# Two self-attention stages and an expert stage with another order of matmuls, copies and banks

**Profiler page.** The page is one execution under the profiler, slowest core; times in us unless marked ns, Lnnn a source line. Parts: engine busy times, 40 slices in busy tenths (PEclk is TensorE's granted clock), DMA queues, the critical chain, the costliest instruction groups (busy, mean ns, idle before and its releaser), DMA issues.

```text
span 309.9 us, 10289 instructions
## 1 busy us (share of the span) xinstructions
PE 287.6 (93%) x4335; PEld 185.8 (60%) x4335; DVE 224.5 (72%) x366; ACT 208.1 (67%) x438; POOL 70.2 (23%) x137
## 2 busy tenths in 40 slices
PE   7945999999999999899889899999999999999996
PEld 6533666767666664444645576666766765445665
DVE  4953889999999983561538999999999852633562
ACT  4746689898998977425432798989889895242340
POOL 6694410010101003520000775010010120200021
PEclk9995999999999999999999999999999999999999
DMA  7974414533222450433100026422222000000000
GB/s 248 411 241 117 157 54 153 182 105 86 74 78 81 154 193 2 161 99 106 45 2 0 3 78 204 147 84 70 84 63 83 25 3 2 2 0 3 0 2 17
DMA packets 10898, 28.06 MB, mean 91 GB/s; under 512 B 2241, under 2 KB 3329, under 8 KB 10466
## 3 DMA queue, kind: packets, MB, share of 16 engines
q1 hardware_dynamic: 10776, 27.16, 26.7%
q10 hardware_dynamic: 74, 0.20, 0.2%
HBM read 20.74 MB, written 6.62 MB: 88 GB/s over the span
## 4 chain that ended last, share of the span: by engine, by line
PE 72%; DVE 16%; DMA 3%; ACT 3%; POOL 2%; issue 2%; ACTq 0%; DVEq 0%; POOLq 0%
PE bank L1043 70%; DVE mx L819 10%; DMA kpair<-k_first_rows 2%; DMA k_first_rows<-kparts 1%; ACT probs L545 1%; DVE kparts L789 1%; DVE k_rest L786 1%; DVE s_neg L874 1%; PE bank L1335 1%; POOL m_rows L427 1%; POOL y L368 1%; PE bank L1299 1%; DVE negm L826 1%; ACTq L276 0%; POOL m_rows L429 0%
## 5 line engine op out<-in xcount | busy, mean ns | idle before, releaser
L819 DVE TENSOR_REDUCE mx<-bank 128x2 f32<-128x1024 f32 x128 | 153.0, 1222 | 18.0 <-PE bank L1043 14.6
L545 ACT ACTIVATE probs<-bank 128x512 f32<-128x512 f32 x256 | 139.3, 595 | 20.2 <-PE bank L1043 16.1
L1043 PE MATMUL bank<-q_exp,kpair 64*128 64x128 bf16 x1024 | 84.7, 218 | 1.9 <-ACT probs L545 1.2
L1043 PE MATMUL bank<-probs,v_all 128*9 128x128 f32 x2048 | 80.3, 274 | 1.1 <-ACT probs L545 1.0
L1043 PE MATMUL bank<-kpair,q_rows 64*128 64x512 bf16 x256 | 73.7, 387 | 7.4 <-DMA kpair<-k_first_rows 6.9
L1043 PEld LDWEIGHTS bank<-q_exp,kpair 64*128 64x128 bf16 x1024 | 55.3, 94 | 31.6 <-issue 12.7
L1043 PEld LDWEIGHTS bank<-probs,v_all 128*9 128x9 f32 x2048 | 43.2, 90 | 16.7 <-ACT probs L545 4.0
L427 POOL CAST m_rows<-negm 128x2 bf16<-128x2 f32 x32 | 6.9, 217 | 145.5 <-DVE negm L826 145.5
L1043 PEld LDWEIGHTS bank<-kpair,q_rows 64*128 64x128 bf16 x256 | 22.7, 93 | 9.2 <-issue 7.3
L482 ACT ACTIVATE v_all<-bank 128x512 f32<-128x512 f32 (+1 forms) x20 | 10.5, 538 | 14.2 <-PE bank L1043 14.2
L1043 PE MATMUL bank<-selq,ident_b 128*128 128x512 bf16 x81 | 19.9, 379 | 0.0
(11 more groups left out here) (218 smaller groups left out, 343.4 us busy)
## 6 DMA issues: line engine op xcount, KB each, us to landing
k_scratch<-kparts SPq DMA_DIRECT2D x24, 256.0 KB, 3.0
kpair<-k_scratch SPq DMA_DIRECT2D x62, 96.0 KB
kpair<-k_scratch SPq DMA_DIRECT2D x62, 64.0 KB
ctxT_s<-in_ctxT SPq DMA_DIRECT2D x4, 512.0 KB, 5.6
mask_s<-in_mask SPq DMA_DIRECT2D x2, 1024.0 KB, 10.0
kpair<-k_scratch SPq DMA_DIRECT2D x62, 32.0 KB
wM<-in_packM SPq DMA_DIRECT2D x1, 1728.0 KB, 7.1
wB<-in_packB SPq DMA_DIRECT2D x1, 599.0 KB, 5.8
```

The lines of the kernel that those rows point to most:

```text
L545: act.activation(probs[:, j % 4, :], bank[:, 4 + j % 2, :], ACT.Exp).then_inc(S("exp_done"), 1)
L819: V.tensor_reduce(mx[n % 2][:, w, :], bank[:, 2 * (w % 2):2 * (w % 2) + 2, :], AX.X, ALU.max) \
L1043: return T.matmul(out_, lhsT=lhsT, rhs=rhs, start=start, stop=stop, **kw)
```

**Old kernel.**

- median of three runs: 310.92 us
- the profiled execution's own time: 311.81 us
- span of its profile: 309.9 us
- TensorE matmuls busy: 287.6 us (93%)
- VectorE busy: 224.5 us (72%)
- ScalarE busy: 208.1 us (67%)
- GpSimd busy: 70.2 us (23%)
- chain that ended last: PE 72%, DVE 16%, DMA 3%, ACT 3%, POOL 2%, issue 2%
- granted clock of TensorE, mean: 0.989 of full speed

**Reference program.**

```python
def _L1_attn_ref(encodings, attn_w, attn_b, out_w, out_b):
    ...
    mask = jnp.arange(n)[:, None] <= jnp.arange(n)[None, :]
    scores = jnp.einsum('bhki,bhqi->bhkq', k, q) / math.sqrt(HEAD)
    scores = jnp.where(mask, scores, NEG_INF)
    probs = jax.nn.softmax(scores, axis=2)
    combined = jnp.einsum('bhkq,bhkl->bhql', probs, v)
    out = combined.transpose(0, 2, 1, 3).reshape(b, n, HIDDEN)
    return out @ out_w.T + out_b
...
def _moe_forward(...):
    tidx, tw = _route(x, router_weight, e_bias)
    g = jnp.einsum('th,eih->tei', x, gate_w)
    u = jnp.einsum('th,eih->tei', x, up_w)
    h = jax.nn.silu(g) * u
    yo = jnp.einsum('tei,ehi->teh', h, down_w)
    combine = jnp.zeros((T, E), tw.dtype).at[jnp.arange(T)[:, None], tidx].add(tw)
    routed = jnp.einsum('te,teh->th', combine, yo)
    shared = _mlp(hidden_states.reshape(-1, H), sh_gate_w, sh_up_w, sh_down_w)
    return (routed + shared).reshape(orig_shape)
...
x = x + _L0_xattn_ref(_layernorm(x), ctx_1024, ...)
x = x + _L0_attn_ref(_layernorm(x), ...)
x = x + _L0_ffn_ref(_layernorm(x), ...)
x = x + _L1_xattn_ref(_layernorm(x), ctx_1024, ctx_1024, ...)
x = x + _L1_attn_ref(_layernorm(x), ...)
x = x + _L1_ffn_ref(_layernorm(x), ...)
```

**Change tried.** In both self-attention stages all subtractions of the second batch come ahead of all values, and the mask of the turned scores is a function of its own (`later`) that TensorE runs before it waits for the turned operands. VectorE copies the first batch's sums, where ScalarE did; ScalarE keeps the second batch's. In the second layer each batch is transposed, copied, projected, added and given its statistics by itself, and filler is shorter and stands elsewhere. In the expert stage eight of nine blocks get a bank of their own and run before the routing weights are waited for; the weights are spread in one row of four, GpSimd takes two blocks where it took four, VectorE six, and the shared block's down projection comes first.

```diff
--- before.py
+++ after.py
@@ -250,10 +250,10 @@
             return v.rearrange("p j (g r) -> p g j r", r=32)[:, :, :, 0]
 
         def r_bank(k):
-            return 6 if k % 2 else 7
+            return (5, 6, 3, 2)[k]
 
         def f_bank(f):
-            return (3, 4, 5, 6, 1, 2, 3, 4, 5)[f]
+            return (3, 4, 5, 6, 1, 2, 7, 0, 4)[f]
 
         def k_bank(l, c):
             return K1_BANK[c] if l else 4 + c
@@ -462,9 +462,9 @@
             bias_v(1)
             norm("n5")
 
-            for f in range(FB // 2):
+            for f in range(2):
                 pool.wait_ge(S("f_inner"), f + 1)
-                pool.wait_ge(S("f_weight"), f // 2 + 1)
+                pool.wait_ge(S("f_weight"), 1)
                 pool.tensor_tensor(f_h[:, f, :], f_h[:, f, :], f_c[:, f, :], ALU.mult).then_inc(S("f_scaled"), 1)
 
 
@@ -614,7 +614,7 @@
 
                 def flat(b):
                     act.wait_ge(S("pv_self"), 8 * l + 4 * b + 4)
-                    copy(o_flat[:, b, :], bank[:, PV_BANK[b], :]).then_inc(S("o_flat"), 1)
+                    copy(o_flat[:, b, :], bank[:, PV_BANK[b], :]).then_inc(S("o_flat2"), 1)
 
                 act.wait_ge(S("oT_p"), l + 1)
                 copy(oT[:, P:2 * P], bank[:, 4, 0:P]).then_inc(S("oT"), 1)
@@ -632,7 +632,6 @@
                     exp_fill(0)
                 for g in range(4):
                     exp_group(0, g)
-                flat(0)
                 if l:
                     exp_fill(1)
                 for g in range(4):
@@ -641,8 +640,9 @@
                 if l == 0:
                     prep_v(1, 1)
                 if l:
-                    act.wait_ge(S("attT_p"), 1)
-                    copy(attT[:, :], bank[:, 3, 0:256]).then_inc(S("attT"), 1)
+                    for b in range(B):
+                        act.wait_ge(S("attT_p"), b + 1)
+                        copy(attT[:, b * P:(b + 1) * P], bank[:, (3, 6)[b], 0:P]).then_inc(S("attT"), 1)
 
 
             act.wait_ge(S("in_R"), 16)
@@ -690,20 +690,13 @@
                 act.wait_ge(S("f_done"), f + 1)
                 act.activation(f_t[:, f, :], bank[:, f_bank(f), 0:256], ACT.Silu).then_inc(S("f_silu"), 1)
 
-            for f in range(6):
+            for f in range(8):
                 silu(f)
             act.wait_ge(S("combT_p"), 1)
-            copy(combT[:, :], bank[0:PARTS * E, 0, 256:512]).then_inc(S("combT"), 1)
-            def weight(k):
-                act.wait_ge(S("rep_done"), k + 1)
-                copy(f_c[:, 2 * k:2 * k + 2, :], bank[:, r_bank(k), :].rearrange("p (i t) -> p i t", i=2)) \
-                    .then_inc(S("f_weight"), 1)
-
-            weight(0)
-            silu(6)
-            silu(7)
-            weight(1)
+            copy(combT[:, :], bank[0:PARTS * E, 3, 0:256]).then_inc(S("combT"), 1)
             silu(8)
+            act.wait_ge(S("rep_done"), 1)
+            copy(f_c[:, 0:2, :], bank[:, r_bank(0), :].rearrange("p (i t) -> p i t", i=2)).then_inc(S("f_weight"), 1)
 
 
         @block.vector
@@ -915,6 +908,8 @@
                 if within:
                     dve.wait_ge(S("norm_xn"), rows_of(ph, 1))
                     within()
+                dve.wait_ge(S("pv_self"), 8 * l + 4)
+                V.tensor_copy(o_flat[:, 0, :], bank[:, PV_BANK[0], :]).then_inc(S("o_flat"), 1)
                 finish(0)
                 dve.wait_ge(S("att"), 2 * l + 1)
                 if l == 0:
@@ -926,9 +921,10 @@
                     link(V.tensor_tensor(x[:, 1, :], att[:, 1, :], x[:, 1, :], ALU.add))
                     stats(1)
                 else:
-                    dve.wait_ge(S("att_out"), 1)
-                    link(V.tensor_tensor(x[:, :, :], bank[:, 4, 0:256].rearrange("p (b d) -> p b d", b=B), x[:, :, :],
-                                         ALU.add))
+                    for b in range(B):
+                        dve.wait_ge(S("att_out"), b + 1)
+                        link(V.tensor_tensor(x[:, b, :], bank[:, PV_BANK[b], 0:P], x[:, b, :], ALU.add))
+                        stats(b)
 
 
             dve.wait_ge(S("in_R"), 16)
@@ -972,7 +968,8 @@
             V.tensor_scalar(bq_s[:, :], B_("bq", 1), SCALE, None, ALU.mult).then_inc(S("bq_s"), 1)
             cross(1)
             self_attention(1, lambda: add_bias(biases[:, 2, :], lambda: None))
-            norm("n5")
+            variance("n5")
+            rows("n5")
 
             dve.wait_ge(S("r_exp"), 1)
             link(V.tensor_scalar(r_e[:, :, :], r_e[:, :, :], 1.0, None, ALU.add))
@@ -1025,7 +1022,7 @@
                 dve.wait_ge(S("f_silu"), f + 1)
                 V.tensor_tensor(f_h[:, f, :], f_t[:, f, :], bank[:, f_bank(f), 256:512], ALU.mult) \
                     .then_inc(S("f_inner"), 1)
-            for f in range(FB // 2, FB):
+            for f in range(2, FB):
                 dve.wait_ge(S("f_inner"), f + 1)
                 dve.wait_ge(S("rep_done"), f // 2 + 1)
                 V.tensor_tensor(f_h[:, f, :], f_h[:, f, :],
@@ -1300,13 +1297,17 @@
                                            s_neg[:, b, j * P:(j + 1) * P], ident)
                     last.then_inc(S("neg_t"), 1)
 
-                def turned(b, groups):
-
-                    pe.wait_ge(S("k_s"), 2 * l + b + 1)
-                    pe.wait_ge(S("qexp"), 2 * l + b + 1)
+                def later(b, groups):
+
+                    pe.wait_ge(S("s_neg"), 2 * l + b + 1)
                     if 3 in groups:
                         pe.wait_ge(S("s_row"), 2 * l + b + 1)
                     mask(b, 1, groups)
+
+                def turned(b, groups):
+
+                    pe.wait_ge(S("k_s"), 2 * l + b + 1)
+                    pe.wait_ge(S("qexp"), 2 * l + b + 1)
                     for g in groups:
                         mm(bank[:, S_BANK[b][g], :], k_s[group(g), b, :],
                            qexp[group(g), b, :, :].rearrange("p j q -> p (j q)"), start=False, stop=False)
@@ -1330,7 +1331,7 @@
 
                 def back(b):
 
-                    pe.wait_ge(S("o_flat"), 2 * l + b + 1)
+                    pe.wait_ge(S("o_flat2"), l + 1) if b else pe.wait_ge(S("o_flat"), l + 1)
                     for g in range(4):
                         last = T.transpose(bank[:, BACK_BANK[b], g * P:(g + 1) * P], o_flat[:, b, g * P:(g + 1) * P], ident)
                     last.then_inc(S("o_back"), 1)
@@ -1362,15 +1363,20 @@
                     pe.wait_ge(S("v_copied"), 8 + 1)
                 mask(1, 0, range(4))
                 scores(1)
+                later(0, range(3))
                 turned(0, range(3))
+                later(0, range(3, 4))
                 turned(0, range(3, 4))
                 subtract(0)
                 neg_rows(1)
+                later(1, range(3))
                 turned(1, range(3))
-                for g in range(4):
-                    values(0, g)
+                later(1, range(3, 4))
                 turned(1, range(3, 4))
                 subtract(1)
+                for b in range(B):
+                    for g in range(4):
+                        values(b, g)
                 if l:
                     pe.wait_ge(S("v_biased"), 2)
                     w = H * VW
@@ -1379,24 +1385,18 @@
                                   B_("upper"), v32[:, b, :, 0:VW])
                     last.then_inc(S("suf"), 1)
                 back(0)
+                keep_clock(7, 2)
+                back(1)
                 if l == 0:
                     prep_v(1, 1)
                 else:
-                    keep_clock(3, 3)
-                for g in range(4):
-                    values(1, g)
-                back(1)
-                if l:
-                    keep_clock(7, 8)
-                    pe.wait_ge(S("att"), 4)
+                    keep_clock(7, 4)
                     for b in range(B):
-                        last = T.transpose(bank[:, 3, b * P:(b + 1) * P], att[:, b, :], ident)
-                    last.then_inc(S("attT_p"), 1)
-                    keep_clock(7, 3)
-                    pe.wait_ge(S("attT"), 1)
-                    for b in range(B):
-                        last = mm(bank[:, 4, b * P:(b + 1) * P], attT[:, b * P:(b + 1) * P], B_("aoT"))
-                    last.then_inc(S("att_out"), 1)
+                        pe.wait_ge(S("att"), 3 + b)
+                        T.transpose(bank[:, (3, 6)[b], 0:P], att[:, b, :], ident).then_inc(S("attT_p"), 1)
+                        keep_clock(7, 2)
+                        pe.wait_ge(S("attT"), b + 1)
+                        mm(bank[:, PV_BANK[b], 0:P], attT[:, b * P:(b + 1) * P], B_("aoT")).then_inc(S("att_out"), 1)
 
             pe.wait_ge(S("m_zero"), 2)
             for i in range(WARM):
@@ -1468,8 +1468,8 @@
             def inner(f):
                 if f == 4:
                     pe.wait_ge(S("r_biased"), 1)
-                elif f >= 6:
-                    pe.wait_ge(S("f_inner"), f - 5)
+                elif f == 8:
+                    pe.wait_ge(S("f_inner"), 2)
                 o = bank[:, f_bank(f), :]
```

(39 more changed lines are left out.)

**Forecast.** TensorE was taken to set the pace in all three stretches, with hand-overs to ScalarE and VectorE. Terms of 1.4, 0.8 and 1.7 us sum to 3.9, less 0.1 for new waits: 307.1 us, range 306.0 to 308.7.

**Outcome.** Faster: a run takes 1.6% less time than it did.

After the change the kernel takes 305.7 us (median of 4 runs, 305.52 to 305.87), where the kernel before took 311.02 us (median of 4 runs in all, 310.61 to 311.8). The ratio on record is 0.984, with a 95% interval of 0.9814 to 0.9865 (the two medians alone give 0.983): it is faster by 1.6 to 1.7%.

What follows compares the result with a forecast made beforehand.

Steps and rivals of the forecast that it cites:

- What TensorE's order saves should reach the end: All three changed stretches: TensorE sets the pace and no DMA moves anything there, so its savings should reach the kernel's end.
- First self-attention, forecast at 0.8 us: Same reordering brings the last turn from 149.97 to about 148.8 us; VectorE's batch 0 work eats some; filler gives 0.4.
- Second self-attention, forecast at 1.4 us: Second turn ends near 281.9 us instead of 282.77 (1.0 us); halved filler leaves about 0.4; variance at 286.0, not 287.44.
- the two batches' projections in series: Second self-attention, behind the halved filler: two shorter chains of transposition, copy and projection follow one another, leaving about 0.4 us.
- Expert stage, forecast at 1.7 us: Routing no longer stops TensorE, filler and wait for transposed weights go; end near 305.4 us, where it was 307.13.
- the blocks fill the time of the routing: Experts: eight blocks without a gap last from 291.34 to 298.6 us, past routing, ready near 297.4, so TensorE never stops.
- The four weight pairs: Experts, behind the transposition and ninth block: four weight pairs on the path, at 0.33 to 0.39 us each.
- VectorE's six products and GpSimd's two should keep ahead of the down projections: Expert stage: products of both engines come early enough for TensorE's down projections; part of the 1.7 us term.
- The nine down projections: Expert stage's last piece on TensorE, behind the weight pairs: nine at 3.84/8 = 0.48 us each.
- The strongest way to the other side: Down projections wait for products, batches' projections stand in series; both later terms vanish or turn: 311.3 us; slower 0.02.

**Why the prediction was right in direction and too small in size.**

The main cause of the 5.3 us is TensorE's order. TensorE sets the pace through most of the three stretches (before, its matmuls were busy for 58.9 of their 62.8 us), and in the new order it delays the next engine less and waits less for it; 4.58 of the 5.32 us between the medians lie in these stretches. By the traces the first self-attention became 0.98 us shorter (21.88 to 20.90), the second 2.02 us (25.15 to 23.13) and the expert stage 1.58 us (15.79 to 14.21). With the expert part alone the kernel took 309.19 us and with the self-attention part alone 307.92, against 310.63 of before in the same session.

- "What TensorE's order saves should reach the end": right. The 110 us between the two self-attention stages changed by 0.04 us at most in eight traces. Its reason, that nothing is moved by DMA in the stretches, holds for the second self-attention and the experts (DMA share 0.01 and below) but not for the first self-attention, where the share was 0.34, at 110 GB/s; nothing on the path waited for these transfers.
- First self-attention, forecast at 0.8 us: 0.98 measured. With the values of batch 0 put back between the turned scores of batch 1 the stage lost 0.86 us of it. The last turn came 1.48 us earlier behind the first maxima (19.63 us before, 18.15 after; 1.2 forecast), and 0.50 of that was given back behind it, where VectorE divides the two batches one behind the other, as forecast (0.4).
- Second self-attention, forecast at 1.4 us as 1.0 up to the second turn and 0.4 behind it: 2.02 measured, and this is the term that was mis-sized. (The 1.0 was taken between 281.9 and 282.77, which is 0.87; to the end of the turn itself, 282.28 + 0.66 = 282.94, it is 1.04.) The turn of batch 1 started 19.99 us behind the first maxima before (282.28 - 262.29) and 18.76 after (278.24 - 259.48), which is 1.23. From it to the variance it was 5.16 (287.44 - 282.28) and is 4.37 (282.61 - 278.24), which is 0.79. The forecast put the two batches' projections in series behind the filler. In fact batch 0's transposition (279.54) starts ahead of batch 1's division (280.01), so only one short chain is left behind the latter. With the end joint again, and the short filler kept, the stage lost 0.73 us; with batch 0's values back between the scores it lost 0.86. The last 0.43 us lie nearly all ahead of batch 1's turn and were not taken apart: batch 1's values run ahead of the suffix sums and filler, VectorE makes the first copy, and there is less filler.
- Expert stage, forecast at 1.7 us: 1.58 measured. That the blocks fill the time of the routing held: with six blocks ahead in place of eight the stage took 15.29 us, 1.08 more, of which about 0.25 is a wait for a PSUM bank that this edit brought in. The four weight pairs, forecast at 0.33 to 0.39 us each, took 1.04 together, and waits took back more than that. The step "VectorE's six products and GpSimd's two should keep ahead of the down projections" failed: the second down projection wants block 0, GpSimd's first product ends only at about 296.8 us, and TensorE's weight load is idle for 0.36 us. The nine down projections took 4.69 us, where 9 x 0.48 = 4.32 was forecast. With four products on GpSimd and one of VectorE's blocks wanted second they took 4.26, and the stage took 13.77 us. The PSUM page of the Trainium skill ("PSUM — Partial Sum Buffer", The four PSUM rules) says that GpSimd cannot touch PSUM. The trace agrees in what the program does: ScalarE first copies the weights to SBUF (0.60 us, at 295.33), and GpSimd starts behind that at 296.07.
- The rest: three stages give 4.58 us, 0.8 more than the 3.8 us that was forecast, and the medians differ by 5.32. The stages alone would have given 311.02 - 4.58 = 306.4 us, inside the forecast range; the 0.74 us more, of which the prediction said nothing, took the time below it. They are the time up to the first self-attention, which in eight executions began at 128.50 to 130.34 us, the kernel after earliest and the kernel before latest, and no part of the change goes with it: the expert part alone began at 129.78, the self-attention part alone at 130.05. In the later runs these two parts gained 1.44 and 2.71 us by their medians, together 4.15, and the four kernels made from the one after took 0.1 to 1.4 us more than its 305.7 us and the change of their stages give. That the 0.74 us is luck of the four runs is the best reading, and it is not shown.
- The strongest way to the other side, that products and projections in series eat both later gains, did not come: waits for products cost about 0.4 us (4.69 against 4.26 for the down projections) and did not cancel the gain.

**What to carry to other kernels.**

Where one engine's fixed program feeds another, put the work that the other waits for ahead of work whose result is wanted later: 1.08 us of matmuls moved behind the last subtraction gave 0.86 us in each of two stages. Fill the time of a serial side computation (here the routing, about 6 us on VectorE) with all independent matmuls that have a bank of their own, and take the addend that comes by the slowest engine late: here GpSimd's product was wanted second, and TensorE's weight load stood idle for 0.36 us. Where the effect looked for is smaller than the start varies (1.84 us here), compare stages between marks in the traces.

**What the runs showed of the hardware that was not expected.**

The same code ahead of cross-attention ended between 24.92 and 26.34 us in the seven traces beside that of before, and at 26.81 in that one. Chains of waits around the round trip of the first keys through memory, first of the kernel before, then of the kernel after:

```profile
15.01 4.33 DMA k_first_rows<-kparts
...
21.00 5.67 DMA kpair<-k_first_rows
```

```profile
14.07 4.82 DMA k_first_rows<-kparts
...
20.57 4.31 DMA kpair<-k_first_rows
```

The same load of the first keys took 5.67 us in one execution and 4.31 in the other. By contrast the stretches behind the first self-attention's first maxima repeat within 0.04 us where their code is the same, also over the 110 us with the second cross-attention in them.

The first cross-attention, from its first long run of matmuls to those maxima, is not as steady: 103.40 to 104.93 us. TensorE stood idle ahead of it, waiting 4.5 to 6.9 us for the first keys, and in that wait the granted clock fell from 1.00 to 0.50 (from 2.4 to 1.2 GHz) in all eight traces. It came back 3.8 us into the matmuls in the kernel after, 3.9 us in the kernel before and 5.8 us with the expert part alone. The mean granted clock of the first 10 us was 0.79 to 0.81 in the three executions of 103.40 to 103.53 us and 0.71 to 0.77 in the five of 103.89 to 104.93 us. The longest of them, that with the joint end, also has an idle time of 0.96 us on TensorE at 111.90 for which the profile names no cause.

The Trainium skill's page "PSUM — Partial Sum Buffer" (section PSUM bank collisions raise a hardware error) wants PSUM guarded by semaphores by bank and quadrant, not by address. The run with six blocks ahead shows a price of such a guard: the wait for VectorE's reading of bank 3 held the transposition until 0.48 us behind the routing weights, where the kernel before, with the transposition in a bank that nobody was reading, started it 0.23 us behind them; that is 0.25 us.
